# A different order of slots in the last attention of a four-block chain: a score one head earlier, uneven slots, and two turns moved

**Profiler page.** The page is one execution under the profiler, slowest core; times in us unless marked ns, Lnnn a source line. Parts: engine busy times, 40 slices in busy tenths (PEclk is TensorE's granted clock), DMA queues, the critical chain, the costliest instruction groups (busy, mean ns, idle before and its releaser), DMA issues.

```text
span 129.7 us, 2734 instructions; the slowest of 8 cores (128.8 to 129.7 us)
## 1 busy us (share of the span) xinstructions
PE 119.6 (92%) x1008; PEld 84.7 (65%) x1008; DVE 89.1 (69%) x249; ACT 60.8 (47%) x126; POOL 39.9 (31%) x77
## 2 busy tenths in 40 slices
PE   6999999999889799999998998899899999987892
PEld 2148889997656366668795575479674577864381
DVE  0368699987998999955988699543585978414322
ACT  4227215654885768646831200291136047586150
POOL 1053446852025799504702200340310111100110
PEclk9999999999999999999999999999999999999999
DMA  4999999800000000000000000000000000000000
GB/s 128 193 234 351 267 281 332 326 32 0 0 8 0 0 0 0 0 5 0 3 0 0 3 5 0 0 0 0 5 0 0 0 5 0 5 5 0 0 0 20
DMA packets 2536, 7.15 MB, mean 55 GB/s; under 512 B 236, under 2 KB 1500, under 8 KB 2268
## 3 DMA queue, kind: packets, MB, share of 16 engines
q1 hardware_dynamic: 2380, 6.72, 17.5%
q10 hardware_dynamic: 144, 0.27, 0.6%
HBM read 6.92 MB, written 0.07 MB: 54 GB/s over the span
## 4 chain that ended last, share of the span: by engine, by line
PE 77%; DVE 13%; issue 3%; ACT 3%; POOL 1%; POOLq 0%; DVEq 0%
PE pp L307 65%; DVE window L1189 3%; DVE early L1189 3%; PE pp L580 3%; PE pp L481 2%; PE pp L386 2%; DVE early L1559 1%; DVE xn L1195 1%; POOL rstd L1031 1%; ACT early L921 1%; PE pp L600 1%; PE pp L517 1%; DVE squares L1419 1%; PE pp L680 1%; DVE X L1198 1%
## 5 line engine op out<-in xcount | busy, mean ns | idle before, releaser
L307 PE MATMUL pp<-zeros 128*128 128x512 bf16 (+1 forms) x88 | 22.8, 404 | 1.5 <-POOL zeros L1033 1.0
L1031 POOL TENSOR_TENSOR rstd<-var,mhalf 128x2 f32<-128x2 f32 (+1 forms) x11 | 7.7, 701 | 46.3 <-DVE var L1195 46.3
L844 ACT ACTIVATE hT<-pp,shf,scl 128x256 f32<-128x256 f32 (+1 forms) x11 | 6.1, 554 | 24.3 <-PE pp L481 24.3
L307 PEld LDWEIGHTS pp<-zeros 128*128 128x128 bf16 (+1 forms) x88 | 8.2, 102 | 8.5 <-issue 2.8
L1621 DVE TENSOR_REDUCE nm<-pp 128x1 f32<-128x512 f32 x16 | 10.1, 684 | 3.0 <-PE pp L307 3.0
L1009 ACT ACTIVATE window<-pp 128x512 f32<-128x512 f32 x16 | 8.5, 599 | 4.6 <-PE pp L307 4.6
L307 PE MATMUL pp<-hT,w_sb 128*128 128x256 f32 (+1 forms) x48 | 10.1, 354 | 0.1
L307 PE MATMUL pp<-kT,early 32*128 32x128 f32 (+1 forms) x80 | 8.9, 355 | 0.1
L307 PEld LDWEIGHTS pp<-hT,w_sb 128*128 128x128 f32 x48 | 7.5, 190 | 2.1 <-ACT hT L844 1.6
L307 PE MATMUL pp<-early,qT 128*128 128x512 f32 x16 | 7.7, 602 | 0.7 <-ACT early L921 0.7
L1189 DVE TENSOR_TENSOR X<-pp,Xb 128x256 f32<-128x256 f32 (+1 forms) x8 | 3.1, 392 | 7.0 <-PE pp L307 6.7
(11 more groups left out here) (230 smaller groups left out, 261.0 us busy)
## 6 DMA issues: line engine op xcount, KB each, us to landing
wm_sb<-wm SPq DMA_DIRECT2D x1, 1290.0 KB, 11.4
w_sb<-w SPq DMA_DIRECT2D x1, 1078.5 KB, 17.3
rw_sb<-rows SPq DMA_DIRECT2D x1, 832.0 KB, 13.7
w_sb<-w SPq DMA_DIRECT2D x1, 790.5 KB, 14.4
early<-adj SPq DMA_DIRECT2D x2, 384.0 KB
w_sb<-w SPq DMA_DIRECT2D x1, 706.0 KB, 18.4
w_sb<-w SPq DMA_DIRECT2D x1, 311.0 KB, 4.9
xT<-xt ACTq DMA_DIRECT2D x1, 266.0 KB, 3.6
```

The costliest lines, as they stand in the source:

```text
L307: return pe.matmul(o, l, r, start=start, stop=stop)
L844: return act.activation(o, i, ACT.Identity, bias=bias, scale=scale)
L1031: return pool.tensor_tensor(o, a, b, op)
```

**Starting point.**

| what | us |
|---|---|
| time, median of 3 runs (lowest to highest) | 131.68 (131.18 to 131.92) |
| the profiled execution's own time | 131.48 |
| its span on the slowest core, core 4 (all cores) | 129.7 (128.8 to 129.7) |
| busy over the span: TensorE, VectorE, ScalarE, GpSimd | 119.6, 89.1, 60.8, 39.9 |
| core 4, 105 to 110 us: TensorE, VectorE, ScalarE busy of 5.00 | 4.94, 3.81, 3.41 |
| core 4, 110 to 115 us: TensorE, VectorE, ScalarE busy of 5.00 | 4.67, 1.64, 3.15 |
| core 4, 115 to 120 us: TensorE, VectorE, ScalarE busy of 5.00 | 3.72, 1.71, 3.55 |
| dividing the output by the sum, 12 heads: reciprocal, product | 0.23, 0.26 |
| the same, 4 heads: reciprocal, product | 0.18, 0.19 |

**Computes.**

```python
def _mha(x, w_qkv, b_qkv, w_ao, b_ao, n_head):        # n_head = 16, hd = 8, T = 512
    q, k, v = jnp.split(x @ w_qkv + b_qkv, 3, axis=-1)
    q = _rope(q.reshape(B, T, n_head, hd)).transpose(0, 2, 1, 3)
    ...
    attn = jnp.einsum('bhqd,bhkd->bhqk', q, k) * (1.0 / np.sqrt(hd))
    attn = jax.nn.softmax(attn, axis=-1)
    out = jnp.einsum('bhqk,bhkd->bhqd', attn, v)
    ...
    return out @ w_ao + b_ao

h = _rmsnorm(x, g1) * (1.0 + scale1[:, None, :]) + shift1[:, None, :]
x = x + _mha(h, w_qkv, b_qkv, w_ao, b_ao, n_head)
h = _rmsnorm(x, g2) * (1.0 + scale2[:, None, :]) + shift2[:, None, :]
return x + _ffn(h, w_fc, b_fc, w_fo, b_fo)
```

**Modification.** The first scores of head 7 are no longer ahead of the first turn of maxima: heads 7 and 8 come right behind it, with matmuls of zeros in the other two lanes, in place of two full matmuls of zeros. The later first scores all come one head earlier. The four mixed slots held two masked blocks and two first scores each. Now the first two do; the third has one masked block and three first scores (heads 13 to 15), and the fourth has three masked blocks and none. The turn of group 2 goes between the third and the fourth slot, and the turn of group 3 behind the fourth, ahead of the masked blocks of places 8 to 11; the values of group 0 move behind those blocks. The values of groups 1 to 3 all come after the last masked blocks, and only then are the outputs turned, into one bank instead of two, so that one reciprocal and one product serve all 16 heads. The copy of group 2's turned maxima moves from VectorE to ScalarE, behind the fifth exponential. The banks are dealt out anew.

```diff
--- before.py
+++ after.py
@@ -254,11 +254,11 @@
 
             return bank(TURN3[e])[:, 3 * P:3 * P + P // 2].bitcast(BF16)
 
-        ST3_HEADS = (2, 3, 0, 1, 6, 7, 4, 5, 8, 9, 10, 11, 12, 13, 14, 15)
-        ST3_BANK = (4, 5, 6, 7, 4, 5, 6, 7, 4, 5, 6, 7, 0, 3, 4, 5)
-        TURN3 = (6, 4, 0, 2)
-        VALUE3 = (1, 1, 1, 6)
-        TOKEN3, OT3_BANK = (7, 2), 0
+        ST3_HEADS = (3, 0, 1, 2, 4, 5, 6, 7, 8, 9, 10, 11, 12, 13, 14, 15)
+        ST3_BANK = (7, 4, 5, 6, 4, 5, 6, 7, 0, 1, 2, 4, 3, 6, 7, 0)
+        TURN3 = (4, 7, 0, 3)
+        VALUE3 = (5, 5, 5, 1)
+        TOKEN3, OT3_BANK = 2, 4
 
         Q3_BANK, K3_BANK = 5, (2, 3)
 
@@ -762,11 +762,11 @@
 
             def l3_tokens(last_turn):
 
-                k = TOKEN3[last_turn]
-                claim(eng, k, "otok3", 1 + last_turn)
+                if not last_turn:
+                    claim(eng, TOKEN3, "otok3", 1)
                 eng.wait_ge(sem("os3"), 1 + last_turn)
                 for e in ((NG3 - 1,) if last_turn else range(NG3 - 1)):
-                    last = pe.transpose(bank(k)[:, tile_cols(e)], os3[:, e, :], ident)
+                    last = pe.transpose(bank(TOKEN3)[:, tile_cols(e)], os3[:, e, :], ident)
                 last.then_inc(sem("ot3_mm"), 1)
 
             def l3_first(heads):
@@ -774,44 +774,46 @@
                     l3_scores(h)
                     l3_score(h).then_inc(sem("s3_mm"), 1)
 
-            def zeros_beside(h):
-
-                for g in ((h + 2) % G3, (h + 3) % G3):
+            def zeros_beside(lanes, banks):
+
+                for g, k in zip(lanes, banks):
                     rows = slice(LANE * g, LANE * g + LANE)
                     for i in range(2):
-                        mm(bank(4 + g).rearrange("p (a q) -> p a q", q=P), zeros[rows, :],
+                        mm(bank(k).rearrange("p (a q) -> p a q", q=P), zeros[rows, :],
                            zeros[rows, :].unsqueeze(1).to_broadcast([LANE, 4, P]))
 
             l3_first(range(0, 4))
             keep_warm(4, 3)
             for k in range(5, 8):
                 keep_warm(k, 0)
-            for h in range(4, 8):
+            for h in range(4, 7):
                 l3_first((h,))
-                zeros_beside(h)
+                zeros_beside(((h + 2) % G3, (h + 3) % G3), (4 + (h + 2) % G3, 4 + (h + 3) % G3))
             eng.wait_ge(sem("consts3"), 3)
             l3_turn_max(0)
-            keep_warm(5, 2)
-            l3_keys((0, 1), (8, 9))
-            l3_keys((2, 3), (10, 11), 1)
-            l3_keys((4, 5), (12, 13))
-            l3_keys((6, 7), (14, 15))
+            l3_first((7, 8))
+            zeros_beside((1, 2), (5, 6))
+            l3_keys((0, 1), (9, 10))
+            l3_keys((2, 3), (11, 12), 1)
+            l3_keys((4,), (13, 14, 15))
             l3_turn_max(2)
+            l3_keys((5, 6, 7))
+            eng.wait_ge(sem("mT3"), 3)
+            l3_turn_max(3)
+            l3_keys((8, 9, 10, 11))
             eng.wait_ge(sem("vv"), 2 * G)
             eng.wait_ge(sem("ones_v"), 4)
             l3_values(0)
-            l3_keys((8, 9, 10, 11))
-            l3_turn_max(3)
+            l3_keys((12, 13, 14, 15))
             l3_values(1)
-            l3_keys((12, 13, 14, 15))
             l3_values(2)
+            l3_values(3)
             l3_tokens(False)
-            l3_values(3)
             l3_tokens(True)
             keep_warm(5, 3)
 
             claim(eng, OT3_BANK, "oT", G + 1)
-            eng.wait_ge(sem("otok3"), 2)
+            eng.wait_ge(sem("otok3"), 1)
             pe.transpose(bank(OT3_BANK)[:, 0:P], o3[:, :, :].rearrange("p h d -> p (h d)"), ident)\
                 .then_inc(sem("oT_mm"), 1)
             claim(eng, 1, "xr", G * 4 + 1)
@@ -1013,7 +1015,10 @@
             for n in range(2):
                 l3_exp(n)
             l3_mT(1)
-            for n in range(2, H3):
+            for n in range(2, 5):
+                l3_exp(n)
+            l3_mT(2)
+            for n in range(5, H3):
                 l3_exp(n)
 
             act.activation(table[:, 0:1], ones[:, 0:1], ACT.Silu)
@@ -1624,26 +1629,18 @@
                 eng.wait_ge(sem("m3_tr"), e + 1)
                 dve.tensor_copy(mt3[:, e, :], turned_max3(e)).then_inc(sem("mT3"), 1)
 
-            for h in range(H3 - 1):
+            for h in range(H3):
                 l3_maximum(h)
-            l3_mT(2)
-            l3_maximum(H3 - 1)
             l3_mT(3)
-
-            def l3_heads(es, k, n):
-                eng.wait_ge(sem("ot3_mm"), n)
-                o = bank(k)[:, es.start * P:es.stop * P].rearrange("p (h c) -> p h c", c=PAD)
-                hs = slice(es.start * G3, es.stop * G3)
-                did(dve.reciprocal(rc3[:, hs], o[:, :, D3]))
-                tt(o3[:, hs, :], o[:, :, 0:D3], rc3[:, hs].unsqueeze(2).to_broadcast([P, hs.stop - hs.start, D3]), ALU.mult)                    .then_inc(sem("otok3"), 1)
 
             eng.wait_ge(sem("pv3_mm"), NG3 - 1)
             dve.tensor_copy(os3[:, 0:NG3 - 1, :].rearrange("p e q -> p (e q)"), bank(VALUE3[0])[:, 0:(NG3 - 1) * P]).then_inc(sem("os3"), 1)
-            l3_heads(slice(0, NG3 - 1), TOKEN3[0], 1)
             eng.wait_ge(sem("pv3_mm"), NG3)
             dve.tensor_copy(os3[:, NG3 - 1, :], bank(VALUE3[NG3 - 1])[:, (NG3 - 1) * P:T]).then_inc(sem("os3"), 1)
-            l3_heads(slice(NG3 - 1, NG3), TOKEN3[1], 2)
-
+            eng.wait_ge(sem("ot3_mm"), 2)
+            o = bank(TOKEN3).rearrange("p (h c) -> p h c", c=PAD)
+            did(dve.reciprocal(rc3[:, :], o[:, :, D3]))
+            tt(o3[:, :, :], o[:, :, 0:D3], rc3[:, :].unsqueeze(2).to_broadcast([P, H3, D3]), ALU.mult).then_inc(sem("otok3"), 1)
 
             eng.wait_ge(sem("proj_mm"), G + 1)
             eng.wait_ge(sem("xb"), 3 * G + 1)
```

**Predicted.** TensorE and VectorE were taken to bound the attention together; blocks +0.3, a turn of 0.16 gone behind them and the division's 0.15 were summed to +0.15 us, giving 131.8 us, range 131.0 to 132.6.

**After the run.**

| | before | after |
|---|---|---|
| time, median (lowest to highest), us | 131.56 (131.18 to 131.92) | 133.28 (132.28 to 134.09) |
| the profiled execution's own time | 131.48 | 133.26 |
| its span on the slowest core (all cores) | 129.7 (128.8 to 129.7) | 131.4 (129.6 to 131.4) |
| mean granted TensorE clock, lowest core | 0.999 | 0.987 |

A forecast was written before the change was run, and what follows sets the result against it.

The forecast's parts named there:

- TensorE will stand about 1.2 us ahead of the turn of group 3: After the fourth slot's end near 110.3: nothing left to fill the time, so TensorE idles 1.2 us where it ran values.
- The last maximum ends 11.0 us after the first begins, 0.6 sooner than before: VectorE's maxima: third slot's scores ready near 108.95, so the last maximum ends near 110.9, some 0.6 us sooner.
- So the turn comes at 11.6 and the blocks start 0.3 later than before, of which 0.16 comes back: Places 8 to 11: turn not before about 111.5, blocks at about 111.6 against 111.34; the 0.16 turn behind them goes.
- The end behind the last exponential costs 0.15 more: Attention's end: dividing 16 heads in one piece instead of 4 costs 0.15 more.
- The sum is +0.15 us: Whole kernel: the terms sum to +0.15 us, no change that would be measured, 131.8 us; within 0.5% given 0.56.
- If the third slot waits less for the maxima, the time is 130.9: Rival on the fast side: turn up to 0.8 us earlier, 130.9 us; faster by over 0.5% given 0.2.
- The idle stretches may add up or cost TensorE's clock: Rival on the slow side: two idle stretches in the slots add up or cost clock, 132.6 us; slower given 0.24.

**Why the prediction was wrong.**

The forecast was 131.8 us, no change; measured were 133.28 against 131.56.

**The main cause.** The turn (transpose) of the last group of maxima was put ahead of four masked blocks that don't need it. The trace shows TensorE taking its matmuls in program order: it stood 1.25 us for the last maxima and their split, while what the blocks read had been copied 1.9 us before the turn (at 110.39, the turn at 112.27). Moving that one turn back behind the blocks let them begin 11.34 us after the first maximum instead of 12.67, and made the attention end 1.16 us sooner on cores at full clock (19.69 us from the first maximum instead of 20.85). Moving it ahead in the kernel before, alone, made it 1.1 us longer (21.0 instead of 19.9). So the other parts of the change gain 0.2 us in the attention (19.69 against 19.90), and the turn's place loses more than they gain. The Trainium skill says the same of the order ("TensorE: Matmul & The Clock Gate", section "Step-by-step: what each phase is for": only weight loads are pulled ahead, the matmuls stay in program order); the trace agrees, with the four masks beginning 0.24 us after the turn and not before it.

**The second cause.** The change leaves two pauses of TensorE, 0.83 us in the third slot and 1.25 ahead of the turn, and on some cores the granted clock fell to 0.50 (1.2 of 2.4 GHz) behind the first of them, for about 3.4 us. Since the slowest core counts, one such core is enough. With matmuls of zeros in both pauses and nothing else changed, the time was 132.53 us and no clock fell in the attention. So of the 1.7 us, about 133.28 - 132.53 = 0.75 are the clock, and the 1.0 that is left is the order (0.95 in the traces). The split is rough: the two kernels were timed in different sessions, each beside the kernel before (ratios 1.0137 and 1.0063), and one of the changed kernel's slowest runs, at 134.09 us, has a core at 132.1 us with a clock of 0.999, which the clock doesn't explain. With the turn moved back and zeros in the first pause the kernel took 131.37, ratio to the kernel before 0.998 [0.996, 1.0001]. The Trainium skill ("TensorE: Matmul & The Clock Gate", section "What's actually happening") says that a hardware block sets this clock by how busy the array has been; the traces agree as far as all nine falls seen inside the attention came at a pause or within 0.8 us behind one, and none came there with both pauses filled.

Point by point:

- *TensorE will stand about 1.2 us ahead of the turn of group 3, as nothing fills the time.* Right: 1.25, though both ends of the wait came 0.8 us later than forecast.
- *The last maximum ends 11.0 us after the first begins, 0.6 sooner than before.* This is the step that failed. It ended at 11.73, 0.16 later than before. Two terms were mis-sized. The second slot's first scores also wait for a maximum, that of head 8, which ended only near 5.8, and the forecast let them start unhindered: the maxima of heads 11 and 12 began at 7.69 instead of 7.22. And from the end of head 11's maximum (near 8.33) to the first matmul that waited for it 0.3 us pass, and from there to the slot's scores 1.2; the forecast had 1.15 for both together. So the third slot's scores came at 9.84 instead of 9.02.
- *So the turn comes at 11.6 and the blocks start 0.3 later than before, of which 0.16 comes back.* It came at 12.43, and the blocks started 1.26 later (12.67 against 11.41). Most of this follows from the step above. Two smaller misses cancel by luck: from the last maximum to the blocks 0.94 us passed where 0.7 were forecast, and 0.41 came back behind them instead of 0.16, so that the last exponential ended 0.85 later.
- *The end behind the last exponential costs 0.15 more, for a division of 16 heads in one piece.* It was 2.58 instead of 2.49, +0.09.
- *The sum is +0.15 us.* Its own terms, 0.26 for the blocks less 0.16 and 0.15 for the division, add up to 0.25. With the last maximum at its measured time, 0.76 later, the same reasoning gives about +1.0, and 0.95 was measured at full clock.
- *If the third slot waits less for the maxima, the time is 130.9.* It waited longer.
- *The idle stretches may add up or cost TensorE's clock.* Named as the rival on the slow side, with 132.6 us, but not in the sum. It happened, and cost more: five of six runs have a core at 0.987, and the time was 133.28.

**What to carry to other kernels.**

An in-order engine should reach an instruction that waits for the latest result only when everything that doesn't need it has been issued: ask of each moved wait what stands behind it, not only when its input comes. Where several engines hand work round in a ring, follow every link (each score that waits for a maximum) and put the measured handover on it, which was 0.3 us here from VectorE's maximum to TensorE's matmul. And where the slowest of eight cores counts, a pause of TensorE can cost more than its length: filling two of them with matmuls of zeros gave back about 0.75 us here without moving any work.

**What the runs showed of the hardware.**

- Pauses of 0.8 to 1.5 us between otherwise dense matmuls were followed by a fall of the clock to half on some cores of a run and not on others that ran the same program. The mean clock of 0.987, which one such fall makes, shows on 10 of 48 core records with pauses of 0.83 and 1.25 us (the change), 7 of 40 with the one of 0.83 alone left, 1 of 32 with the one of 1.25 alone, and 21 of 32 with pauses of 0.3 and 1.5. With both filled it shows on 1 of 88, and that fall lay in the loading of the first weights; with the turn moved back and the first pause filled on 1 of 80, in a run that was not traced. Where the fall lay is seen only in the traced run of each kernel.
- The length of a pause doesn't decide it alone. With one of 1.0 us in the kernel before, none of 24 core records (two runs and the traced one) showed 0.987, and in 27 runs of the kernel before itself, whose traced cores 4 and 6 have a pause of 0.77 us near the end of the attention, no core's mean clock was under 0.99. Why these were harmless stays open.
- What a fall costs differed by what followed: 0.65 to 0.8 us where a wait of 1.25 us stood behind it and shrank to 0.34 to 0.52, 1.34 where none did, and 1.4 to 1.6 behind the turn.
- A faster order can draw more falls: with the slots shared out evenly the attention was 0.38 us shorter at full clock, and the kernel still took 133.59 us.
